# Block-masked keys written by GpSimd in two instructions instead of one, and new interleaving tables

**Trace summary.** One profiled execution on the slowest core, in us unless ns is written; L12 is line 12 of the kernel. 1 busy time (PEld: TensorE's weight loads), 2 busy tenths in 40 slices (PEclk: granted clock), 3 DMA queues, 4 the chain that ended last, 5 costly groups with the idle time before them and its releaser, 6 DMA issues.

```text
span 6641.9 us, 137404 instructions
## 1 busy us (share of the span) xinstructions
PE 6013.4 (91%) x57524; PEld 3096.6 (47%) x57524; DVE 4612.0 (69%) x9657; ACT 3477.9 (52%) x6721; POOL 411.7 (6%) x164
## 2 busy tenths in 40 slices
PE   7999999998999999999999999999999999999996
PEld 4444444444444444444444444444444444444442
DVE  4667677677677676776766776777767767767765
ACT  3555455555555554555545555555555455555552
POOL 0000000000000000000000000000000000000000
PEclk7999999999999999999999999999999999999998
DMA  1000000000000000000000000000000000000000
GB/s 48 8 23 23 22 13 13 23 23 23 16 14 18 23 23 21 13 13 23 23 23 16 17 15 23 23 23 11 14 23 23 23 17 17 13 23 23 21 12 21
DMA packets 93112, 131.13 MB, mean 20 GB/s; under 512 B 22092, under 2 KB 75468, under 8 KB 91992
## 3 DMA queue, kind: packets, MB, share of 16 engines
q1 hardware_dynamic: 92504, 122.34, 7.4%
HBM read 19.48 MB, written 12.85 MB: 5 GB/s over the span
## 4 chain that ended last, share of the span: by engine, by line
PE 73%; DVE 20%; ACT 5%; issue 2%; DMA 0%; SPq 0%; DVEq 0%; ACTq 0%
PE lbank L604 36%; PE wbank L604 30%; PE wbank L705 6%; DVE pr L1202 3%; DVE mx L1200 2%; DVE qf L1281 2%; DVE vbd L1189 2%; DVE qf L1317 2%; ACT pts L972 1%; ACT xw L947 1%; DVE xl L1215 1%; DVE lrs L1234 1%; DVE lxparts L1238 1%; ACT lrs L997 1%; ACT lrs L999 1%
## 5 line engine op out<-in xcount | busy, mean ns | idle before, releaser
L1291 DVE TENSOR_TENSOR qf<-qf,lbank 128x392 f32<-128x392 f32 x1024 | 537.5, 559 | 403.8 <-PE lbank L604 394.5
L972 ACT ACTIVATE pts<-wbank 98x392 f32<-98x392 f32 x1024 | 508.0, 496 | 483.6 <-PE wbank L705 479.5
L1002 ACT ACTIVATE ex<-lbank,cst 112x512 f32<-112x512 f32 x896 | 582.3, 684 | 327.3 <-PE lbank L604 327.3
L1051 POOL TENSOR_TENSOR kbd<-ks,cst 128x1568 f32<-128x1568 f32 x128 | 359.0, 2826 | 5972.1 <-DVE ks L1181 5972.1
L1009 ACT ACTIVATE ex<-lbank,cst 128x392 f32<-128x392 f32 x1024 | 557.4, 585 | 323.0 <-PE lbank L604 323.0
L1200 DVE TENSOR_REDUCE mx<-wbank 113x8 f32<-113x392 f32 x1024 | 573.5, 560 | 204.9 <-PE wbank L604 200.8
L1267 DVE SCALAR_TENSOR_TENSOR kf<-ex,lbank 112x512 f32<-112x512 f32 x896 | 578.4, 683 | 196.7 <-ACT ex L1002 195.4
L969 ACT ACTIVATE pr<-pr 113x392 f32<-113x392 f32 x1024 | 539.5, 527 | 316.5 <-DVE pr L1202 313.0
L604 PE MATMUL wbank<-xh,wts 128*128 128x392 f32 x1536 | 571.2, 512 | 101.7 <-DVE xh L1172 72.4
L705 PE MATMUL wbank<-cst,pr 113*98 113x113 f32 x4096 | 608.4, 272 | 46.0 <-ACT pts L972 42.9
L1281 DVE SCALAR_TENSOR_TENSOR qf<-ex,lbank 128x392 f32<-128x392 f32 x1024 | 527.6, 558 | 128.0 <-ACT ex L1009 124.8
(11 more groups left out here) (161 smaller groups left out, 9181.8 us busy)
## 6 DMA issues: line engine op xcount, KB each, us to landing
qf<-lxh SPq DMA_DIRECT2D x512, 98.0 KB, 2.2
xsa<-lxparts SPq DMA_DIRECT2D x512, 49.0 KB, 1.9
xin<-x_dram SPq DMA_DIRECT2D x32, 392.0 KB, 4.5
xsb<-lxparts SPq DMA_DIRECT2D x256, 49.0 KB, 1.9
out_dram<-yo SPq DMA_DIRECT2D x32, 392.0 KB, 3.2
qf<-weights_dram SPq DMA_DIRECT2D x1, 1600.0 KB, 6.3
qf<-consts_dram SPq DMA_DIRECT2D x1, 1536.0 KB, 12.5
cst<-consts_dram SPq DMA_DIRECT2D x1, 1434.0 KB, 9.3
```

What stands on the lines that cost most here:

```text
L972: nc.scalar.activation(pts[:, (u - 2) % PTS_SLOTS, :, :, :].rearrange("p a b (m q) -> p (a b) m q", m=2), bank[0:2 * WTOK, :].rearrange("p ...
L1002: nc.scalar.activation(ex[0:TILE, s[1] % 3, :], bank[0:TILE, :], ACT.Exp, bias=C("minus1", TILE)).then_inc(e_ready, 1)
L1051: nc.gpsimd.tensor_tensor(kbd[:, j, :, :, :], ks[:, j, :].rearrange("p (w q) -> p w q", q=WTOK).unsqueeze(2).broadcast_to(wide), C("headma ...
L1291: V.tensor_tensor(qf[:, u, :], qf[:, u, :], bank[:, 0:HALF], ALU.mult).then_inc(qn_ready, 1)
```

**Starting point.**

- median of 3 timed runs: 6645.31 us (6641.97 to 6648.06)
- profiled execution, its own time: 6643.68 us
- its span in the trace: 6641.9 us
- mean granted TensorE clock: 0.974
- TensorE busy: 6013.4 us, 91% of the span
- VectorE busy: 4612.0 us, 69%
- ScalarE busy: 3477.9 us, 52%
- GpSimd busy: 411.7 us, 6%, 164 instructions
- chain that ended last, by engine: PE 73%, DVE 20%, ACT 5%, issue 2%

**Reference program.**

```python
def wmsa(x, wqkv, bqkv, wp, bp, n_heads, mask=None):
    ...
    attn = jnp.einsum('bwhnd,bwhmd->bwhnm', q, k) * scale
    if mask is not None:
        attn = attn + mask[None]
    attn = jax.nn.softmax(attn, axis=-1)
    out = jnp.einsum('bwhnm,bwhmd->bwhnd', attn, v)
    ...
    return out @ wp + bp
...
# per image: x = block(x, shift 0); x = block(x, shift 3)      "window" phase
# t = t + linear_attention(layer_norm(t)); then top-2 experts  "linear" phase
```

**Patch.** The keys' instruction is split in two, each over 4 of the 8 window columns and each with an increment of `kbd_ready`. TensorE waits for the first ahead of unit 0 and for the second ahead of unit 4. All three tables are new: the order within the window steps and within the linear steps stays as it was, and what changes is which linear steps of image i-1 come between which window steps of image i, on each engine by itself. The sums of the tables (153) are the same. The arithmetic and every other instruction are the same. Some places as the tables put them (number of linear steps): before the first unit of the first block TensorE had 5 after `("qk", 0, 1)` and has 2; after `("norm", 1, 1, 0)` of the last normalisation it had 3 and has 16.

```diff
--- before.py
+++ after.py
@@ -268,15 +268,15 @@
 
 
 
-AFTER_PE = (4, 1, 0, 1, 0, 2, 1, 0, 0, 3, 2, 2, 2, 1, 1, 2, 1, 0, 3, 1, 4, 2, 0, 3, 0, 2, 1, 3, 0, 0, 2, 2, 2, 4, 1,
-            2, 1, 0, 1, 1, 2, 0, 0, 2, 2, 4, 4, 3, 2, 1, 0, 0, 1, 3, 2, 2, 2, 3, 1, 4, 0, 2, 1, 2, 5, 2, 3, 2, 3, 1,
-            1, 2, 0, 2, 0, 0, 3, 1, 0, 2, 0, 0, 0, 1, 1, 3, 5, 3, 9, 3, 0, 0, 0)
-AFTER_ACT = (4, 0, 0, 0, 2, 0, 0, 0, 0, 0, 11, 0, 1, 1, 1, 1, 0, 2, 2, 2, 3, 3, 1, 0, 2, 2, 2, 1, 1, 0, 2, 1, 7, 0, 4,
-             0, 0, 0, 0, 1, 2, 0, 0, 1, 4, 1, 0, 0, 2, 0, 3, 0, 1, 13, 1, 0, 5, 1, 2, 2, 0, 6, 0, 0, 11, 0, 0, 0, 2,
-             0, 3, 1, 2, 0, 2, 0, 0, 0, 1, 2, 5, 0, 0, 8, 1, 1, 1, 3, 4, 5, 0, 0, 0)
-AFTER_DVE = (3, 0, 0, 5, 0, 0, 0, 1, 0, 3, 3, 0, 2, 0, 3, 1, 0, 2, 2, 4, 2, 2, 0, 0, 2, 2, 0, 0, 2, 3, 0, 1, 9, 0, 0,
-             1, 0, 0, 0, 3, 3, 0, 0, 3, 5, 2, 2, 2, 0, 4, 1, 1, 0, 3, 1, 3, 2, 1, 3, 0, 4, 2, 1, 4, 0, 4, 4, 2, 2, 2,
-             2, 1, 1, 0, 2, 1, 1, 0, 1, 0, 1, 1, 1, 2, 1, 1, 6, 1, 2, 11, 0, 0, 0)
+AFTER_PE = (1, 4, 3, 1, 0, 0, 0, 0, 0, 2, 0, 1, 5, 2, 0, 3, 0, 0, 2, 1, 2, 0, 2, 2, 1, 2, 1, 3, 0, 0, 1, 2, 2, 2, 0,
+            3, 5, 3, 1, 1, 1, 1, 0, 4, 4, 3, 0, 1, 5, 1, 1, 0, 0, 3, 2, 2, 2, 0, 7, 0, 2, 1, 0, 3, 2, 4, 4, 0, 4, 0,
+            3, 2, 0, 4, 0, 0, 1, 0, 0, 0, 1, 1, 1, 1, 1, 16, 0, 0, 4, 3, 0, 0, 0)
+AFTER_ACT = (1, 3, 0, 0, 0, 2, 0, 1, 1, 0, 3, 6, 0, 1, 2, 0, 1, 1, 2, 1, 4, 0, 2, 0, 2, 0, 2, 4, 0, 0, 1, 0, 0, 4, 5,
+             4, 1, 2, 0, 1, 1, 2, 0, 7, 0, 1, 1, 4, 0, 1, 1, 0, 7, 2, 0, 1, 8, 0, 2, 0, 0, 9, 0, 2, 0, 5, 2, 0, 0, 0,
+             5, 0, 2, 0, 3, 2, 0, 0, 0, 0, 9, 0, 0, 12, 0, 0, 4, 0, 0, 3, 0, 0, 0)
+AFTER_DVE = (1, 0, 0, 6, 1, 0, 0, 1, 0, 2, 2, 2, 2, 0, 2, 0, 2, 1, 1, 3, 0, 3, 0, 0, 2, 1, 3, 0, 2, 2, 1, 0, 0, 4, 2,
+             2, 6, 1, 1, 1, 2, 0, 7, 0, 0, 4, 1, 6, 0, 0, 1, 1, 2, 0, 3, 2, 3, 3, 3, 0, 3, 0, 1, 4, 4, 0, 6, 2, 0, 2,
+             1, 0, 2, 0, 2, 2, 0, 0, 0, 2, 1, 1, 5, 13, 0, 0, 0, 2, 1, 4, 0, 0, 0)
 
 
 def merged_steps(after=AFTER_PE):
@@ -695,7 +695,8 @@
                     if u < UNITS and u % 2 == 0:
                         if u == 0:
                             pe.wait_ge(qs_ready, nth(n, 4, 2 * t + j))
-                            pe.wait_ge(kbd_ready, nth(n, 4, 2 * t + j))
+                        if u % GROUPS == 0:
+                            pe.wait_ge(kbd_ready, nth(n, 8, 4 * t + 2 * j + u // GROUPS))
                         scores_of_pair(n, t, j, u)
                     if 2 <= u < UNITS + 2:
 
@@ -1047,10 +1048,12 @@
                 elif s[0] == "qk":
                     _, t, j = s
                     pool.wait_ge(ks_ready, nth(n, 4, 2 * t + j))
-                    wide = [128, WCOLS, HEADS, WTOK]
-                    nc.gpsimd.tensor_tensor(kbd[:, j, :, :, :],
-                                            ks[:, j, :].rearrange("p (w q) -> p w q", q=WTOK).unsqueeze(2).broadcast_to(wide),
-                                            C("headmask").unsqueeze(1).unsqueeze(3).broadcast_to(wide), ALU.mult).then_inc(kbd_ready, 1)
+                    wide = [128, WCOLS // 2, HEADS, WTOK]
+                    for v in range(2):
+                        at = slice(v * WCOLS // 2, (v + 1) * WCOLS // 2)
+                        nc.gpsimd.tensor_tensor(kbd[:, j, at, :, :],
+                                                ks[:, j, :].rearrange("p (w q) -> p w q", q=WTOK)[:, at, :].unsqueeze(2).broadcast_to(wide),
+                                                C("headmask").unsqueeze(1).unsqueeze(3).broadcast_to(wide), ALU.mult).then_inc(kbd_ready, 1)
 
             def linear(n, s):
                 pass
```

**Forecast.** The prediction took TensorE to bound the kernel, with only its waits able to change. About 10 us of waits were to close, summed as 6645 - 9 = 6636 us, with a range of 6595 to 6682 us.

**Effect.** Slower: a run takes 1.2% more time than it did.

The kernel became slower: 6721.41 us (6719.75 to 6733.96, 4 runs) against 6646.69 us (6641.97 to 6656.22, 4 runs), a ratio of 1.0115 with a 95% interval of 1.0097 to 1.0132. That is 75 us, or 2.4 us for each of the 31 images in the steady part.

A forecast was written before the change was run, and what follows sets the result against it.

The forecast's parts named there:

- a small gain: Whole kernel: faster by over 0.2% was given 0.42, within 0.2% 0.27, slower by over 0.2% 0.31.
- That TensorE bounds the kernel: Steady stretch of 183 us: TensorE busy for 167.3 us, VectorE for 125.5; the 15.7 us of TensorE idling can be won.
- That splitting the masked keys' instruction removes nothing: GpSimd's masked keys: two instructions bring columns 0 to 3 forward by 1.4 us, into slack already there.
- That nothing of TensorE's work goes and only waits can close or open: TensorE, whole kernel: its work stays, so the time hangs on the tables through waits alone.
- That the wait for the normalised input stays at 2.2 us an image: TensorE's wait for VectorE's first normalised input: VectorE's order ahead is unchanged, so its 72.4 us in all stay.
- That some 10% of the three other large waits close: TensorE's waits for bfloat16 parts, freed score banks and gates, 118.6 us: about 10 us close, 0.3 us an image.
- The way to the other side: Between TensorE's last two variances: 16 linear steps leave score units less filling; 1.2 us waits in 31 images, about 6682 us.

**Why the prediction was wrong.**

The prediction was 6636 us, with a range of 6595 to 6682 us and the likeliest outcome a small gain; measured were 6721 us.

**That TensorE bounds the kernel** was right: it is busy for 91% of the span before and after, and the chain of waits names it for 73 and 76%.

**That splitting the masked keys' instruction removes nothing** was right. With the split alone the kernel took 6642.8 us beside 6641.8 us of before. The keys were ready some 5 us ahead of the scores already.

**That nothing of TensorE's work goes and only waits can close or open** is the step that failed. The matmuls are the same 57524, but their busy time rose by 67 us, from 6013.4 to 6080.0 us, because the granted clock fell from 0.974 to 0.963. The prediction counted busy time as fixed and did not name the clock at all, though the page before shows a mean clock of 0.974, so that part of the time already passed at half speed and more could. The main cause of the outcome lies in the new tables: with them alone, and the keys in one instruction, the kernel took 6729.8 us. They cost in two ways. At full clock (seen with matmuls of no result added into TensorE's waits, in both kernels) an image takes 202.4 us with the new tables and 201.1 us with the old ones, 37 to 40 us over 31 images; that is waiting. The other 35 to 38 us, by subtraction, are half clock: two weak stretches of an image (TensorE busy for 4.6 of 7.2 us, and for 3.5 of 6.2 us) are followed by 6.8 and 3.4 us at 1.2 GHz, in nearly every image instead of some. That the clock is a cause was shown by those added matmuls: the kernel after came down from 6721 to 6675 us and the one before from 6642 to 6607 us, with more work, and at the two places right behind the filled waits the clock fell in no image. (In the plain kernels TensorE's idle time over the span rose by only 9 us, from 628.5 to 637.9 us, since slower matmuls eat waits that stand behind them.)

**That the wait for the normalised input stays at 2.2 us an image**, because VectorE's order ahead of it is unchanged, failed too: it rose to 2.7 us. VectorE's order is indeed the same there, and sets when the input is ready: from its first normalising of `lxh` to that of the input it took 5.26 us before (3041.27 to 3046.53) and after (3075.76 to 3081.02). But the prediction left out how much TensorE has to do until then. The normalised input of image i stands on VectorE behind the bfloat16 parts of image i-1, which begin with the latter's variance matmuls (`lrs`). TensorE's timeline from there on, before:

```profile
3039.15 1.56 PE L604 MATMUL lbank<-lrs,cst 128*128 128x392 f32 x4 [0.60 <-ACT lrs L993]
3040.55 1.59 PE L604 MATMUL wbank<-xw,cst 128*128 128x392 f32 x4
3042.80 1.55 PE L604 MATMUL wbank<-rs,cst 128*128 128x392 f32 x4 [0.67 <-ACT rs L953]
3044.20 0.93 PE L798 MATMUL lbank<-cst,lxh 128*112 128x128 f32 x7
3047.30 2.92 PE L604 MATMUL wbank<-xh,wts 128*128 128x392 f32 x8 [2.18 <-DVE xh L1172]
```

And after:

```profile
3073.06 0.82 PE L604 MATMUL lbank<-xl,cst 128*128 128x392 f32 x2
3073.72 1.74 PE L604 MATMUL lbank<-lrs,cst 128*128 128x392 f32 x4
3075.29 0.88 PE L604 MATMUL wbank<-xw,cst 128*128 128x392 f32 x2
3076.01 0.82 PE L604 MATMUL wbank<-rs,cst 128*128 128x392 f32 x2
3077.41 0.98 PE L799 MATMUL lbank<-cst,lxh 128*112 128x128 f32 x7 [0.59 <-DVE lxh L1227]
3078.23 0.82 PE L604 MATMUL wbank<-rs,cst 128*128 128x392 f32 x2
3081.79 4.29 PE L604 MATMUL wbank<-xh,wts 128*128 128x392 f32 x8 [2.74 <-DVE xh L1175]
```

Before, 1.59 + 1.55 + 0.93 = 4.1 us of work lay between the `lrs` group and the projection; after, with 0.82 us for the second `rs` group, it is 0.88 + 0.82 + 0.98 + 0.82 = 3.5 us, since one of the centring groups now stands ahead. The chain itself, from the end of the `lrs` group to the projection, takes about as long (6.6 us before, 6.3 us after). The first 9 entries of the tables, this start of the image, also opened the wait for the loaded image (0.8 us in each image) and one for `lxh` (0.6 us), and closed those for `rs` and `lrs` (0.7 and 0.6 us). These 9 entries alone took the kernel before from 6642 to 6687 us. With the added matmuls, at full clock, these waits sum to 0.5 + 0.7 + 0.6 = 1.8 us an image before (input, `rs`, `lrs`) and 1.1 + 0.8 + 0.6 = 2.5 us after (input, loaded image, `lxh`). So an estimate from these rows is 0.7 us an image or some 22 us of plain waiting for the start, and the rest of its 45 us would be half clock; no run separates the two there.

**That some 10% of the three other large waits close** failed. The waits for the bfloat16 parts, the freed score banks and the gates went from 118.6 to 48.3 + 54.4 + 10.8 = 113.5 us, 5 us instead of the 10 expected (10% of 118.6 is 11.9, and the sum took off 9). And the one that shrank, for the gates, was not closed by the tables. Over the whole span of the two kernels with added matmuls, the one before first, where the clock stays full at the projection ahead of the gates, it is the same:

```profile
PE lbank L605 <- DVE gparts L1383: 45.1, 32, 9.2
PE lbank L605 <- DVE gparts L1386: 45.1, 32, 9.2
```

In the kernel before without them it was 1.16 us in the image that kept the clock and nothing in the one that lost it:

```profile
3013.36 0.52 PE L604 MATMUL lbank<-identb,gparts 112*96 112x112 bf16 x7 [1.16 <-DVE gparts L1373]
...
3417.92 0.86 PE L604 MATMUL lbank<-identb,gparts 112*96 112x112 bf16 x7
```

Meanwhile the wait for the freed score banks rose, at full clock from 0.8 to 1.1 us an image, and smaller waits, which the sum left out, opened: TensorE's idle time rose from 14.7 to 15.9 us an image at full clock, with the added matmuls in both. The sum looked only at what might close.

**The way to the other side** named the 16 linear steps in one block and 1.2 us of new waits an image, for 6682 us. The size of the waits was met, by chance: at full clock it is 1.2 to 1.3 us. The place was not. 45 to 49 of the 75 us come with the start of the image, the first 9 entries of the tables: alone they took the kernel before to 6687 us, without the block of 16, and with them put back the kernel after came down from 6721 to 6673 us. The clock came on top and took the time past the range.

The Trainium skill, "TensorE: Matmul & The Clock Gate", section "Terms", puts the penalty of half clock at half of the time spent in it. By that the additional 497 - 345 = 152 us would be an estimate of 76 us, the whole loss, and it is tempting, as it fits. The measurement decides otherwise: half of the loss is there in images at full clock. Where TensorE has waits right behind, a slow matmul eats the wait instead of moving the end, as with the gates above; in the kernel before, of two images that both followed a fall, the one whose own clock fell for 3.4 us among the first experts took 202.84 us and the one without a fall 202.83 us.

**What to carry to other kernels.**

In a kernel that is 90% busy on TensorE, read the mean granted clock beside the busy time before saying that work stays the same: here it went from 0.974 to 0.963, and the same matmuls took 67 us longer. A wait that shrinks may only have been eaten by slower matmuls ahead of it, as the one for the gates. When an order of work is laid out anew, look for stretches of many short waits on TensorE just ahead of a dense group, and count the waits that are not there yet as well as those that may close. Matmuls with no result in such waits are a cheap test of how much of a loss is the clock, and here they made even the kernel before 0.5% faster.

**What was not expected of the hardware.**

The clock fell after stretches with no single long wait: ahead of the projection the longest wait was 1.31 us, the others 0.59 and 0.68 us (ahead of the next image's first queries and keys it was 2.74 us). Whether it fell was not a matter of those instructions alone, as it fell in 18 of 30 images of one kernel in one and the same sequence. In the kernel after, the falls repeated at a distance of 204.8 us, image after image, and the image took 204.8 to 205.0 us in the same stretch of the run: the kernel's period and the clock's falls kept step. Why the falls come in nearly every image of one order and not of another was not settled by these runs. A change far away in the image is enough: with only the start of the image new, the fall at its end came in 30 of 30 images instead of 18. The number of falls does not give the time by itself: with the split alone it came in 24 of 30 images, some of them shorter, and both the half-clock time over the span (341 us beside 344) and the kernel's time were those of before.

The half clock also stretched the instructions by less than two: 24 matmuls of the projection took 5.88 us instead of 3.21 us, a factor of 1.83, with the clock at half throughout. The ends of matmuls are modelled in the profile; from the start of the first to the start of the next group it is 5.73 us instead of 3.07 us, a factor of 1.87.
